# Order and placement of ScalarE's small instructions in a recurrent cell with two mixture-of-experts layers

**Profiler page.** The page is one execution under the profiler, slowest core; times in us unless marked ns, Lnnn a source line. Parts: engine busy times, 40 slices in busy tenths (PEclk is TensorE's granted clock), DMA queues, the critical chain, the costliest instruction groups (busy, mean ns, idle before and its releaser), DMA issues.

```text
span 1654.7 us, 40618 instructions
## 1 busy us (share of the span) xinstructions
PE 1337.8 (81%) x8252; PEld 1153.9 (70%) x8252; DVE 1492.4 (90%) x14446; ACT 1437.8 (87%) x5827; POOL 50.4 (3%) x60
## 2 busy tenths in 40 slices
PE   6778888888888888788878888888888888878777
PEld 6677776676667667667766766676677667667666
DVE  4799999999999998999999999999999999998883
ACT  3698898999989998898999989899998999988882
POOL 0000000000000000000000000000000000000000
PEclk9787699999999999999999999999999999998797
DMA  5404022040401304040040404004050310404000
GB/s 130 110 3 110 1 57 56 5 110 5 109 2 40 74 5 110 5 99 12 19 95 5 110 4 94 18 14 100 5 109 1 81 34 7 106 4 109 3 4 2
DMA packets 43500, 81.28 MB, mean 49 GB/s; under 512 B 23856, under 2 KB 32880, under 8 KB 37104
## 3 DMA queue, kind: packets, MB, share of 16 engines
q1 hardware_dynamic: 43248, 78.67, 21.4%
HBM read 75.43 MB, written 3.21 MB: 48 GB/s over the span
## 4 chain that ended last, share of the span: by engine, by line
DVE 58%; ACT 17%; PE 13%; issue 11%; POOL 0%; ACTq 0%; DVEq 0%; POOLq 0%
DVE PR L894 20%; DVE UU L913 12%; DVE WT L907 8%; DVE HG L852 7%; DVE QS L902 5%; ACT SR L651 4%; ACT QS L644 4%; PE up L408 3%; DVE DEL L894 2%; PE acc_ps L429 2%; ACT ST L588 2%; PE up L409 2%; ACT HS L552 2%; ACT SQ L576 2%; ACT QBLK L600 1%
## 5 line engine op out<-in xcount | busy, mean ns | idle before, releaser
L894 DVE CUSTOM_DVE_ANT_0 PR<-SR,KB 128x33 f32<-128x33 f32 x4096 | 618.9, 188 | 83.8 <-ACT SR L651 77.6
L651 ACT ACTIVATE SR<-UU 128x64 f32<-128x64 f32 x2048 | 525.3, 257 | 73.3 <-DVE UU L913 34.0
L644 ACT ACTIVATE QS<-SR,BN 128x32 f32<-128x32 f32 x2048 | 553.4, 318 | 34.0
L408 PE MATMUL up<-XT,WU 128*128 128x256 f32 (+1 forms) x1152 | 371.4, 406 | 206.2 <-DVE HG L852 202.4
L913 DVE TENSOR_TENSOR UU<-QS,WT 128x64 f32<-128x64 f32 x2048 | 447.6, 219 | 9.2 <-DVE WT L907 0.4
L907 DVE TENSOR_TENSOR WT<-KB,DEL 128x64 f32<-128x64 f32 x2048 | 444.9, 217 | 1.0
L408 PEld LDWEIGHTS up<-XT,WU 128*128 128x128 f32 x1152 | 185.1, 202 | 284.6 <-DVE HG L852 278.5
L429 PE MATMUL acc_ps<-WD,HG 128*128 128x128 f32 x2048 | 342.8, 284 | 9.8 <-DVE HG L852 8.4
L429 PEld LDWEIGHTS acc_ps<-WD,HG 128*128 128x128 f32 x2048 | 320.2, 199 | 38.5 <-DVE HG L852 16.7
L894 DVE DVE_READ_ACCUMULATOR2_ANT DEL<- 128x1 f32 x4096 | 333.7, 81 | 0.5 <-issue 0.5
L409 PE MATMUL up<-CT,SEL 128*128 128x256 f32 (+1 forms) x1152 | 324.3, 365 | 0.0
(11 more groups left out here) (100 smaller groups left out, 642.7 us busy)
## 6 DMA issues: line engine op xcount, KB each, us to landing
KB<-key_rows SPq DMA_DIRECT2D x192, 264.0 KB, 9.7
KB<-key_rows SPq DMA_DIRECT2D x64, 198.0 KB, 3.7
KB<-key_rows SPq DMA_DIRECT2D x64, 66.0 KB, 2.0
key_rows<-KT SPq DMA_DIRECT2D x32, 66.0 KB, 2.2
WU<-in_w_up SPq DMA_DIRECT2D x4, 512.0 KB, 6.6
WD<-in_w_down SPq DMA_DIRECT2D x4, 512.0 KB, 7.1
XX<-in_x SPq DMA_DIRECT2D x32, 32.0 KB, 2.1
out_y<-X1OUT SPq DMA_DIRECT2D x32, 32.0 KB, 1.9
```

The costliest lines, as they stand in the source:

```text
L408: pe.matmul(to[:, cols], WU[:, e, :, :], XT[p % 2][:, both, :], start=True, stop=True)
L644: ins = act.activation(QS[:, 1, :, hh], half_of(SR, (t - 1) % RING, 1).rearrange("p (j g) -> p g j", g=2)[:, hh, :], ACT.Identity, scale=B ...
L651: act.activation(half_of(SR, t % RING, h), UU[:, h, :, :].rearrange("p j g -> p (j g)"), ACT.Tanh).then_inc(s_done, 1)
L894: ins = dve.tensor_tensor_reduce(PR[:, g, :], rows_of(SR, (t - 1) % RING, h)[:, hh, :], rows_of(KB, t, h)[:, hh, :], 1.0, 0.0, ALU.mult, A ...
```

**Starting point.**

- median of 3 runs: 1654.99 us (1654.23 to 1656.16)
- the profiled execution, its own time: 1656.54 us
- its span in the trace: 1654.7 us
- VectorE (DVE) busy: 1492.4 us, 90%
- ScalarE (ACT) busy: 1437.8 us, 87%
- TensorE (PE) busy: 1337.8 us, 81%
- granted TensorE clock, mean: 0.943 of full
- chain that ended last: DVE 58%, ACT 17%, PE 13%, issue 11%

**Computes.**

```python
x = x + 0.5 * ffn(layernorm(x))      # shared expert + 8 of 64 routed experts of width 64
x = x + cell(layernorm(x))
x = x + 0.5 * ffn(layernorm(x))
# the cell: 8 heads, S is 32 x 32 per head and sequence, one step per token
def step(S, inp):
    k, v, q, beta = inp
    kn = k / (jnp.linalg.norm(k, axis=-1, keepdims=True) + 1e-06)
    retrieved = jnp.einsum('bhij,bhj->bhi', S, kn)
    delta = v - retrieved
    S = jnp.tanh(beta[..., None] * S + delta[..., None] * kn[..., None, :])
    Sq = jnp.einsum('bhij,bhj->bhi', S, q)
    return (S, Sq * silu(Sq))
```

**Change tried.** In every step ScalarE's odd slot is worked off behind the tanh of the second half instead of ahead of it, and so ahead of the decay products. The sums of an expert pass move from behind the decay products to ahead of them. The four copies of the answers get a step each (slots 17, 19, 21, 23 and 81, 83, 85, 87) instead of three steps for four; the four query placements move from the end of one iteration (slots 118, 121, 122, 125) to the start of the next (3, 7, 11, 15); some other slots of ScalarE move by one to four.

```diff
@@ -92,11 +92,11 @@
 XN, BIASED, MAX, REPLACE, CHOSEN, PICKED = (39, 40), 47, (51, 52), (55, 56), 59, 60
 TOTAL, SCALED, INVERSE, WEIGHTS = 63, 64, 67, (68, 71)
 ROUTE_DVE = (STATS, AGGR, EPS, XN, BIASED, MAX, REPLACE, CHOSEN, PICKED, TOTAL, SCALED, INVERSE, WEIGHTS)
-ROUTE_PE, ROUTE_ACT = (41, 44, 72), (42, 45, 73)
+ROUTE_PE, ROUTE_ACT = (41, 44, 72), (43, 45, 73)
 FIRST_ROUTE_DVE = ((112, 0), (113, 0), 114, (116, 0), 117, (118, 0), (119, 0), 120, 121, 122, 123, 124, (125, 0))
 FIRST_ROUTE_PE, FIRST_ROUTE_ACT = (115, 117, 125), (116, 118, 126)
 LAST_ROUTE_DVE = ((0, 31), (0, 32), 34, (0, 37), 43, (0, 44), (0, 45), 46, 47, 48, 49, 50, (0, 51))
-LAST_ROUTE_PE, LAST_ROUTE_ACT = (38, 40, 52), (40, 42, 53)
+LAST_ROUTE_PE, LAST_ROUTE_ACT = (38, 40, 52), (39, 41, 53)
 
 
 def route_slots(k):
@@ -128,13 +128,13 @@
     return 2 * (BATCH * b + BATCH + 7)
 
 
-TAKES = ((82, 84, 85, 86), (18, 20, 21, 22))
-CELL_SILU, CELL_PRODUCT, CELL_MATMUL, CELL_SUM = (88, 24), (95, 27), 28, 29
+TAKES = ((81, 83, 85, 87), (17, 19, 21, 23))
+CELL_SILU, CELL_PRODUCT, CELL_MATMUL, CELL_SUM = (91, 25), (95, 27), 28, 29
 SUMS_AFTER = 39
 INPUTS_DVE = (83, 84, 87, 91, 103, 107, 108, 111)
 INPUTS_PE = (92, 94, 98, 102)
-INPUTS_ACT = (93, 97, 101, 105, 109, 113, 117)
-QUERIES_PE, QUERIES_ACT = 112, (118, 121, 122, 125)
+INPUTS_ACT = (93, 97, 101, 107, 111, 115, 119)
+QUERIES_PE, QUERIES_ACT = 112, (3, 7, 11, 15)
 PLACE_V = {2: ((1, 0), (1, 1))} | {STARTS[r] - 6 + 2 * b: ((r, b),) for r in range(2, NGRP) for b in range(B)}
 
 GD, GT, GA = 11, 3, 3
@@ -681,8 +681,8 @@
                     if there(k) and slot == INPUTS_ACT[n]:
                         cell_inputs(k, n + 1)
                 for g in range(G):
-                    if there(k) and slot == QUERIES_ACT[g]:
-                        place_queries(k, g)
+                    if there(k - 1) and slot == QUERIES_ACT[g]:
+                        place_queries(k - 1, g)
 
             def iteration(k):
                 if k == 1:
@@ -694,16 +694,16 @@
                     if there(k - 1):
                         new_state(k - 1, t, 0)
                     background(k, 2 * t)
-                    background(k, 2 * t + 1)
                     j, after = (k - 1, t + 1) if t + 1 < STEPS else (k, 0)
                     if there(k - 1):
                         new_state(k - 1, t, 1)
+                    background(k, 2 * t + 1)
+                    for p in (k, k + 1):
+                        if ffns(p) and sums_after(p) == (k, t):
+                            sums(p)
                     if there(k - 1) and there(j):
                         for hh in range(2):
                             decayed(j, after, hh)
-                    for p in (k, k + 1):
-                        if ffns(p) and sums_after(p) == (k, t):
-                            sums(p)
                     if there(k - 1) and t in PLACE_V:
                         for r, b in PLACE_V[t]:
                             place_v(k - 1, r, b)
```

**Estimate beforehand.** The prediction took the VectorE-ScalarE recurrence as the bound. Gains of 2.9 less 0.9 cost gave 2.0 us per tile, 32 us over 16 tiles, taken as 30: 1625 us, between 1606 and 1649.

**Effect.** Change in run time: -3.5%.

| | before | after |
|---|---|---|
| median | 1655.58 us (4 runs) | 1597.13 us (1595.62 to 1597.46, 4 runs) |
| ratio, 95% interval | | 0.9646 (0.963 to 0.9663) |
| span in the trace | 1654.7 us | 1595.5 us |
| VectorE (DVE) busy | 1492.4 us, 90% | 1485.0 us, 93% |
| ScalarE (ACT) busy | 1437.8 us, 87% | 1400.0 us, 88% |

The account below looks back on a forecast made before the run.

Parts of the forecast that it names:

- The bound: Recurrence between VectorE and ScalarE: VectorE busy 90%; its 77.6 us idle before L894, 4.9 us per tile, is what's reachable.
- The answers' copies: Small ScalarE instructions ahead of the second half's tanh; moved behind it, they give back about 1.2 us per tile.
- The query placements: Cost 0.45 us each ahead of the second half's tanh; behind it, they give back 0.9 us per tile.
- The other small instructions: Other small ScalarE instructions ahead of the second half's tanh; moved behind it, they give back 0.6 us per tile.
- The wait for TensorE: ScalarE copy costing 1.25 us: only 0.2 us per tile gained, since ScalarE still stands still, one instruction later.
- The cost: About ten small instructions behind even steps lose idle time they used to fill, under 0.1 us each, 0.9 per tile.
- The forecast's way to a slower kernel: Some 26 moved instructions each delay the decay products 0.2 us uncovered: 83 us against 60 gained, about 1678 us; slower 0.08.

**Why the prediction was right in its direction and wrong in its size.**

The main cause of the 58.5 us: the tanh of the second half no longer queues on ScalarE behind a small instruction, and the small instructions stand, one at a time and mostly in odd steps, where VectorE's gate product of the next step covers the delay of the decay products. (A decay product multiplies the state by its decay; the subtraction of the next step needs it.) VectorE's idle time before its product with the state (L894) fell from 83.8 to 14.1 us of the span. It takes both parts of the change: with the order alone the kernel came to 0.9892 of the time before, with the slot numbers alone to 0.9983, with both to 0.9646. By estimate some 8 us of the gain are TensorE's clock, which came along with it.

Point by point, in microseconds per tile as forecast and as worked out from the two traces over the third to the fifteenth tile. A gain of steps is net: what the delayed decay products cost in these steps is already taken off.

- **The bound was read rightly, but the gain was sized too small: 2.9 forecast, 4.50 measured.** The forecast said that VectorE bounds the kernel and that nearly all of its steady idle time, 77.6 us before the product with the state, waits for a tanh of ScalarE and is what the change can reach. That wait is 7.6 us now. Per tile it fell from 4.53 to 0.03 us. The forecast counted 2.9 us of it as gained and, but for the copy that waits for TensorE, gave no reason why the rest should stay. This is the step that failed by the largest amount.
- **The answers' copies: 1.2 forecast, 1.40 measured** (0.68 in one half of the tile, 0.72 in the other). The mechanism was right. The waits for the tanh in these steps were 1.66 us and all went; 0.42 us of waits for the decay products came up there, behind the even steps 10 and 42.
- **The query placements: 0.9 forecast, 1.05 measured** (1.55 gained at the end of a tile, 0.50 lost at its start). With the placements alone moved back to the end, the kernel took 0.9714 of the time before instead of 0.9646. The forecast's claim that an odd step covers them holds for the first two only: behind the last two, which write the partitions from 64 on, the next step takes 1.68 and 1.70 us instead of 1.46 and 1.48.
- **The other small instructions: 0.6 forecast, 1.02 measured** (0.46 in the step after the copy to `XT`, 0.56 in the step with the copy to `VN`). The term was sized too small. Both waited for TensorE ahead of the tanh; ScalarE's wait before the copy to `VN` fell from 7.5 us in all to 1.3. That copy also moved from step 52 to step 53. With the slot numbers of the change and the order of the kernel before, step 53 took the same 1.40 us, and only the step behind it was 0.12 us longer: most of this half of the term is the later slot. The copy to `XT` needed both parts: its step took 2.07 us with the order alone, 2.06 with the slots alone and 1.61 with both.
- **The wait for TensorE: 0.2 forecast, 0.73 measured.** This step failed in its mechanism. I held that ScalarE would stand still as long as before, one instruction later. In fact the wait itself shrank: ScalarE stood idle before this copy for 12.7 us in all before and 4.1 us after. Before, the granted clock of TensorE had dropped to its lower level, 1.2 GHz, in steps 13 to 15 of six of twelve tiles (the third to the fourteenth); there the step took 2.9 to 3.35 us, and 1.7 us at the full 2.4 GHz. ScalarE waited 1.33 to 1.47 us before the copy in these six tiles and at most 0.13 us in the others. The wait of VectorE of 1.25 us from which the forecast reasoned stands in one of the six; at the full clock there was none. After, none of these tiles has a stretch at the lower level. With this one copy put back ahead of the tanh, and all else as after, the clock stayed full and the step took 1.71 us instead of 1.59: the copy's own place is worth 0.12 us, the clock the rest.
- **The cost: 0.9 forecast, 0.79 measured, but elsewhere.** I had charged ten small instructions behind even steps with just under 0.1 us each for the idle time that they used to fill. VectorE's idle time before the subtraction rose from 0.53 to 1.32 us per tile. Of this, 0.50 us are waits for the decay products behind three even steps only (0.26 us behind step 10, 0.16 behind 42, 0.06 behind 48), and 0.29 us are shorter gaps in steps 0 to 8, behind the placements in odd steps, where the forecast had seen no cost. Around the copy to `CT` in step 36 the next interval went from 1.28 to 1.31 us, and behind three instructions of the cell's inputs (steps 46, 48 and 50) the intervals became shorter, from 1.46, 1.39 and 1.55 us to 1.45, 1.36 and 1.51.

Why the clock dropped is not shown. In the kernel before, six of its nine drops between the third and the fourteenth tile begin in step 12 or 13, right behind two waits of VectorE for the tanh, and two more in step 1, right behind the waits of steps 60 to 63. The drops in steps 13 to 15 are fewer where these waits are fewer: six tiles of twelve before, four with the slots alone, three with the order alone, none after. That less waiting keeps the clock up fits this, but was not tested by itself. What TensorE did just ahead does not tell the tiles apart. Windows of the kernel before, at the same place in the sixth tile, whose clock stayed full, and in the eighth, whose clock fell at 756.0 us (busy time and count of PE, PEld, DVE, ACT, POOL; PEclk; DMA share, GB/s):

```profile
557.79:559.39 1.60, 0.82 (x8) 0.85 (x8) 1.23 (x14) 1.50 (x7) 0.00 (x0) 1.00 0.00 0
753.10:754.70 1.60, 0.82 (x8) 0.85 (x8) 1.23 (x14) 1.50 (x7) 0.00 (x0) 1.00 0.02 5
```

TensorE was busy 0.82 of 1.60 us in both. The Trainium skill says in "TensorE: Matmul & The Clock Gate", section "Part 1: The HAM clock gate", that the clock is gated by how busy TensorE has been. That the drops stand behind waits that held up its work agrees with it; the two windows alone do not show it.

The net terms of the steps sum to 1.40 + 1.05 + 1.02 + 0.73 = 4.20, against 4.22 for a tile; the remaining steps sum to nothing. By VectorE's time the same tile gives 4.50 us less of waits for the tanh, 0.61 us less of busy time, and 0.79 us more of idle time before the subtraction, together 4.32. The forecast took 2.9 less 0.9. Of the missing 2.2 us, 1.6 come from the waits for the tanh (0.6 of the waits that went are the clock's), 0.6 from the busy time, which the forecast put at nothing, and 0.1 from the cost; 0.1 went the other way in other gaps. Where nothing waits, VectorE's instructions overlap a little: at 792.20 us of the trace before an outer product takes 0.21 us, and the next instruction starts after 0.14. Fewer waits would so give less busy time, though no run tests this by itself.

The forecast's way to a slower kernel, that every moved instruction delays the decay products with nothing to cover it, names a real effect. With the query placements behind the tanh of even steps instead of odd ones the kernel took 0.9718 of the time before instead of 0.9646, and the subtraction waited 27.7 us for the decay products instead of 11.6. With the order changed and the slots left alone these waits were 28.2 us and took back more than half of the 46.5 us by which the waits for the tanh fell. So moving an instruction behind the tanh only trades one wait for another unless its step has the room. The forecast named this as the way to a slower kernel; with both parts of the change it took back 16.1 us of idle time before the subtraction, against 69.7 us won before the product with the state.

**What to carry to other kernels.**

When two engines pass a recurrence back and forth, filler work on one of them has a price that depends on the exact gap and on the parity of the step: look for what VectorE does between the delayed result and its use, and put one filler there, behind the instruction that releases the other engine. Test order and placement together, since each alone brought 1.1% and 0.2% and both 3.5%. And when a stall sits in front of a copy from another engine, look at that engine's clock in the fast and in the slow instances before calling the order guilty.

**What the runs showed of the hardware.**

In these kernels, the query placements and the answers' copies, ScalarE instructions on 64 and 32 partitions, overlap with their neighbours only when they begin at partition 0. In all of these cases the tanh ahead takes 0.26 us. A query placement on partitions 0 to 63 starts 0.16 us after the tanh's start and the next instruction follows it 0.36 us later; one on partitions 64 to 127 starts after 0.28 and is followed after 0.49 us, though both have the same shape and about the same duration (0.46 and 0.47 us). The answers' copies on 32 partitions behave alike: the first, from partition 0, starts 0.16 us after the tanh and is followed 0.15 us later, the others, from partition 32, 64 and 96, after 0.28 and 0.28 us. Timeline of the kernel after, ScalarE, steps 1 and 5:

```profile
709.60 0.26 ACT L651 ACTIVATE SR<-UU 128x64 f32<-128x64 f32 x1
709.76 0.46 ACT L600 ACTIVATE QBLK<-kq_ps,MASK 64x256 f32<-64x256 f32 x1
710.12 0.54 ACT L644 ACTIVATE QS<-SR,BN 128x32 f32<-128x32 f32 x2
...
715.34 0.26 ACT L651 ACTIVATE SR<-UU 128x64 f32<-128x64 f32 x1
715.62 0.47 ACT L600 ACTIVATE QBLK<-kq_ps,MASK 64x256 f32<-64x256 f32 x1
716.12 0.54 ACT L644 ACTIVATE QS<-SR,BN 128x32 f32<-128x32 f32 x2
```

So such an instruction costs 0.77 us from the tanh's start to the next instruction instead of 0.52. With the order of the placements swapped, so that the upper partitions came in steps 1 and 3, the long intervals moved along, from those after steps 6 and 8 (1.68 and 1.70 us) to those after steps 2 and 4 (1.68 and 1.61 us).

The Trainium skill says in "ScalarE: Activation LUTs", section "What ACT_TABLE_LOAD costs", that ACTIVATEs back to back overlap by about 93 ns. The instructions from partition 0 agree, with 0.26 less 0.16, that is 0.10 us of overlap; those from partition 32 on show none. Why that is, no run here tells.
